# Keys and values of attention 2 made beside the sort and loaded ready-made

### What is the reference?

```python
x = x + L0_xattn(layernorm(x), ctx_1024)   # 16 heads of 8, position bias
x = x + L0_ffn(layernorm(x))               # 15 experts, top 3, and a shared expert
x = x + L1_xattn(layernorm(x), ctx_1024)   # the one below
x = x + L1_ffn(layernorm(x))               # 16 experts, top 2, and a shared expert

def _L1_xattn_ref(decoder_hidden_state, encoder_hidden_state, wq, bq, wk, bk, wv, bv, wo, bo):
    q = jnp.einsum('bqe,hed->bhqd', decoder_hidden_state, wq) + bq[None, :, None, :]
    k = jnp.einsum('bke,hed->bhkd', encoder_hidden_state, wk) + bk[None, :, None, :]
    v = jnp.einsum('bke,hed->bhkd', encoder_hidden_state, wv) + bv[None, :, None, :]
    scores = jnp.einsum('bhqd,bhkd->bhqk', q, k) * scale
    attn = jax.nn.softmax(scores, axis=-1)
    ctx = jnp.einsum('bhqk,bhkd->bhqd', attn, v)
    return ctx.transpose(0, 2, 1, 3).reshape(B, SQ, H * D) @ wo + bo
```

### Which lines change?

A new function, `second_keys`, makes the keys and values of attention 2 for two context groups in each of the 16 turns of the sort. Its pieces are put between the sort's own instructions on TensorE, ScalarE and VectorE, and SP stores the finished `kstage` (512 KB) and `vst` (512 KB, with its constant columns) of each group to memory. In the diff `now` and `was` are the first context group of this turn and the second one of the turn before. The sort's gate and up results of the shared expert have one bank each instead of two, since the other halves now hold the context's work. Attention 2 no longer loads, turns or projects the context: four DMAs load a group's keys into `kst` and one loads its values into `vst`. Not shown are the other waits and counts that follow from this: attention 2's ScalarE and VectorE steps without the key and value pieces, and the pages' semaphores, which are now the sort's and count on.

```diff
@@ attention, sync: spread_keys @@
-            at_least(sp, k_staged, h.times(2, 2))
-            stand_alone(sp, mem)
+            if not layer:
+                at_least(sp, k_staged, h.times(2, 2))
+                stand_alone(sp, mem)
             at_least(sp, scores_done, h.times(2 * AT, -2 * AT))
             stand_alone(sp, mem)
             for h4 in range(HQ):
                 rows = slice(32 * h4, 32 * h4 + 32)
+                if layer:
+                    sp.dma_start(mem.kst[rows, h.u, h4, :, :].bitcast(F32).rearrange("p j t -> p (j t)"),
+                                 image_of(keys[rows], h)).then_inc(k_spread[h.u], 16)
+                    continue
                 sp.dma_start(mem.kst[rows, h.u, h4, :, :].bitcast(F32), mem.kstage[rows, :, :].bitcast(F32))\
                     .then_inc(k_spread[h.u], 16)
+
+        def load_values(h):
+
+            at_least(sp, pv_done, h.times(AT, -AT))
+            stand_alone(sp, mem)
+            sp.dma_start(mem.vst[:, h.u].rearrange("p n d -> p (n d)"), image_of(vals, h)).then_inc(v_loaded[h.u], 16)
 
...
+            for s, v in x_ready["keys"]:
+                sp.wait_ge(s, v)
             for h in (first, first + 1):
                 load_x(h)
-                load_ctx(h)
+                spread_keys(h)
+                load_values(h)
             return
         if layer:
             keep_sum(first)
             if exists(g + 3):
                 if not layer:
                     load_x(g + 3)
-                load_ctx(g + 3)
+                    load_ctx(g + 3)
             if exists(g + 3) and layer:
                 keep_sum(g + 3)
-            if exists(g + 1):
+            if exists(g + 1) and not (layer and exists(g + 1) and not exists(g + -1)):
                 spread_keys(g + 1)
+                if layer:
+                    load_values(g + 1)
...
@@ attention, tensor: transposes, stack, step @@
+            if layer:
+                at_least(pe, xcT_ready, h.times(1))
+                for t in range(AT):
+                    last = nc.tensor.transpose(tp_v[:, t * P:(t + 1) * P], mem.xn[:, h.u, t, :], mem.ident[:])
+                last.then_inc(tr_done, 1)
+                return
...
-            if n == 0:
+            if n == 2 * layer:
...
             if exists(g + 1):
-                stack(g + 1, 0)
+                stack(g + 1, 2 * layer)
             if exists(g + -2):
                 project_o(g + -2)
-            if exists(g + 1):
+            if exists(g + 1) and not layer:
                 project_v(g + 1)
                 stack(g + 1, 1)
             if exists(g + -1):
                 values(g + -1, 1)
-            if exists(g + 1):
+            if exists(g + 1) and not layer:
                 stack(g + 1, 2)
...
+def second_keys(nc, sem, mem, dram):
+
+    loaded, turned, copied = [sem(f"ctx_loaded{u}") for u in range(2)], sem("c_turned"), sem("c_copied")
+    w_loaded, tr_done, qk_done, v_done, v_ready = (sem(n) for n in ("w_loaded", "tr_done", "qk_done", "v_done", "v_ready"))
+    projected, high_ready, low_ready, stacked, staged = (sem(n) for n in ("c_projected", "c_hi", "c_lo", "c_stacked", "k_staged"))
+    pv_done, spread_before = sem("pv_done"), sem("k_spread1")
+    keys_stored, vals_stored = sem("keys_stored"), [sem(f"vals_stored{u}") for u in range(2)]
+    value_bank, key_bank = mem.banks[0][:, 512:1024], mem.banks[1][:, 512:1024]
+    turned_ps, values_ps = value_bank[:, 0:AN], value_bank[:, AN:2 * AN]
+    cT, hi_lo = mem.oT, mem.qk[:, :, AN:2 * AN]
+    ct = dram["ctx"].rearrange("(g t p) d -> p g t d", t=AT, p=P)
+
+    def sync(sp, what, c):
+        if what == "weights":
+            sp.wait_ge(qk_done, AG)
+            sp.wait_ge(v_done, AG)
+            sp.dma_start(mem.wk[:], dram["wk1"]).then_inc(w_loaded, 16)
+            sp.dma_start(mem.wv[:], dram["wv1"]).then_inc(w_loaded, 16)
+            sp.dma_start(mem.bqk[:], dram["bqk"]).then_inc(w_loaded, 16)
+            sp.dma_start(mem.bv[:], dram["bv"].to_broadcast([P, D])).then_inc(w_loaded, 16)
+        if what == "load" and c < AG:
+            if c < 2:
+                sp.wait_ge(tr_done, AG)
+            else:
+                sp.wait_ge(turned, c - 1)
+            sp.dma_start(mem.ctx[:, c % 2], ct[:, c, :, :]).then_inc(loaded[c % 2], 16)
+        if what == "store_values":
+            sp.wait_ge(v_ready, AG + c + 1)
+            sp.dma_start(dram["vals"][c * P:(c + 1) * P, :], mem.vst[:, c % 2].rearrange("p n d -> p (n d)"))\
+                .then_inc(vals_stored[c % 2], 16)
+        if what == "store_keys":
+            sp.wait_ge(staged, 2 * (AG + c + 1))
+            sp.dma_start(dram["keys"][c * P:(c + 1) * P, :], mem.kstage[:].bitcast(F32).rearrange("p j t -> p (j t)"))\
+                .then_inc(keys_stored, 16)
+
+    def tensor(pe, what, c):
+        if what == "turn":
+            pe.wait_ge(loaded[c % 2], 16 * ((AG + c) // 2 + 1))
+            pe.wait_ge(v_ready, AG + c)
+            for t in range(AT):
+                last = nc.tensor.transpose(turned_ps[:, t * P:(t + 1) * P], mem.ctx[:, c % 2, t, :], mem.ident[:])
+            last.then_inc(turned, 1)
+        if what == "values":
+            if c == 0:
+                pe.wait_ge(w_loaded, 16 * 9)
+            pe.wait_ge(copied, c + 1)
+            for b in range(2 * AT):
+                for h2 in range(2):
+                    last = nc.tensor.matmul(values_ps[h2 * S:(h2 + 1) * S, b * 64:(b + 1) * 64], cT[:, b * S:(b + 1) * S],
+                                            mem.wv[:, h2 * 64:(h2 + 1) * 64], start=True, stop=True)
+            last.then_inc(v_done, 1)
+        if what == "project":
+            pe.wait_ge(copied, c + 1)
+            pe.wait_ge(staged, 2 * (AG + c))
+            nc.tensor.matmul(key_bank[:, 0:AN], mem.wk[:], cT[:], start=True, stop=True).then_inc(projected, 1)
+        if what in ("stack0", "stack1"):
+            n = int(what[-1])
+            if n == 0:
+                pe.wait_ge(high_ready, c + 1)
+                pe.wait_ge(low_ready, c + 1)
+            else:
+                pe.wait_ge(staged, 2 * (AG + c) + 1)
+            for jj in range(2):
+                for part in range(2):
+                    last = nc.tensor.matmul(key_bank[:, jj * AN:(jj + 1) * AN], mem.stack[:, 1, part, 2 * n + jj, :],
+                                            hi_lo[:, part, :], start=(part == 0), stop=(part == 1))
+            last.then_inc(stacked, 1)
+
+    def scalar(act, what, c):
+        if what == "copy":
+            act.wait_ge(turned, c + 1)
+            if c:
+                act.wait_ge(projected, c)
+                act.wait_ge(v_done, AG + c)
+            nc.scalar.copy(cT[:], turned_ps).then_inc(copied, 1)
+        if what == "high":
+            act.wait_ge(projected, c + 1)
+            if c:
+                act.wait_ge(stacked, 2 * c)
+            nc.scalar.activation(hi_lo[:, 0, :], key_bank[:, 0:AN], ACT.Identity, bias=mem.bqk[:, 1:2]).then_inc(high_ready, 1)
+        if what in ("stage0", "stage1"):
+            n = int(what[-1])
+            act.wait_ge(stacked, 2 * c + n + 1)
+            if n == 0 and c:
+                act.wait_ge(keys_stored, 16 * c)
+            if n == 0 and not c:
+                act.wait_ge(spread_before, 16 * HQ * (AG // 2))
+            nc.scalar.copy(mem.kstage[:, 2 * n:2 * n + 2, :].rearrange("p j t -> p (j t)"), key_bank[:, :]).then_inc(staged, 1)
+
+    def vector(dve, what, c):
+        if what == "low":
+            dve.wait_ge(high_ready, c + 1)
+            nc.vector.scalar_tensor_tensor(hi_lo[:, 1, :], key_bank[:, 0:AN], mem.bqk[:, 1:2], hi_lo[:, 0, :].bitcast(F32),
+                                           ALU.add, ALU.subtract).then_inc(low_ready, 1)
+        if what == "place":
+            dve.wait_ge(v_done, AG + c + 1)
+            if c < 2:
+                dve.wait_ge(pv_done, AT * AG)
+            else:
+                dve.wait_ge(vals_stored[c % 2], 16 * (c // 2))
+            for h2 in range(2):
+                part = slice(h2 * S, (h2 + 1) * S)
+                src = values_ps[part].rearrange("p (b n d) -> p b n d", b=2 * AT, n=HP)
+                to = mem.vst[part, c % 2, :, h2 * DH:(h2 + 1) * DH].rearrange("p (b n) d -> p b n d", b=2 * AT)
+                bias = mem.bv[part, h2 * 64:(h2 + 1) * 64].rearrange("p (n d) -> p n d", n=HP)
+                last = nc.vector.tensor_tensor(to, src, bias.unsqueeze(1).to_broadcast([S, 2 * AT, HP, DH]), ALU.add)
+            last.then_inc(v_ready, 1)
+
+    done = [(keys_stored, 16 * AG)] + [(s, 16 * (AG // 2)) for s in vals_stored]
+    return dict(sync=sync, tensor=tensor, scalar=scalar, vector=vector), done
+
+
...
     gu01, gu23, misc, y0, xt_ps, tail = mem.banks
-    gate_ps = [gu01[:, 0:512], gu01[:, 512:1024]]
-    up_ps = [gu23[:, 0:512], gu23[:, 512:1024]]
+    gate_ps, up_ps = gu01[:, 0:512], gu23[:, 0:512]
...
@@ expert_sort, tensor @@
-        def gate_up(g, b):
+        def gate(g, b):
             pe.wait_ge(xT_ready, g + 1)
```

(127 more changed lines are left out.)

70 lines of the change are left out of this document (36 added, 34 removed).

### Where does the old version spend its time?

How to read it: one execution, slowest core, us unless ns; L and a number is a source line. 1 busy time by engine, 2 the same in 40 slices (tenths; PEclk the granted TensorE clock), 3 DMA queues, 4 the chain that set the end, 5 groups by cost and what they waited for, 6 DMA issues and landing times. The chain is left out here.

```text
span 1793.4 us, 42510 instructions
## 1 busy us (share of the span) xinstructions
PE 1569.1 (87%) x13077; PEld 1222.5 (68%) x13077; DVE 1278.4 (71%) x3581; ACT 1056.9 (59%) x1906; POOL 946.0 (53%) x1075
## 2 busy tenths in 40 slices
PE   7999999976766749999658999999779999999998
PEld 6888888853333425555347888888667777777776
DVE  3999999976555515544248999998767878787775
ACT  3777777753333315555347777788655665656564
POOL 4444444427777753333366666665135655555554
PEclk9999999998677769999869999999979999999999
DMA  2433334432222237777435555555410101010100
GB/s 80 101 95 94 94 98 101 124 124 85 84 84 71 79 109 209 212 210 212 154 97 127 135 134 137 139 139 133 118 52 19 37 18 36 18 35 18 35 12 24
DMA packets 173371, 173.91 MB, mean 97 GB/s; under 512 B 20912, under 2 KB 137264, under 8 KB 173008
## 3 DMA queue, kind: packets, MB, share of 16 engines
q1 hardware_dynamic: 157008, 135.10, 27.2%
q0 software_dynamic: 16256, 37.51, 7.7%
HBM read 85.24 MB, written 53.74 MB: 77 GB/s over the span
## 5 line engine op out<-in xcount | busy, mean ns | idle before, releaser
L1560 POOL TENSOR_TENSOR ff_hl<-probs,ff_hh 128x512 fp32r<-128x512 f32 x128 | 166.5, 1301 | 199.0 <-ACT ff_hh L1264 199.0
L426 PE MATMUL bank<-qk,wd 128*128 128x256 f32 x1024 | 192.4, 311 | 36.1 <-DVE qk L705 26.2
L889 POOL DMA_INDIRECT parts<-paged,slot_now x192 | 185.7, 967 | 66.8 <-issue 53.3
L1949 POOL DMA_INDIRECT sorted<-s_xn,s_posu x192 | 186.7, 972 | 64.5 <-issue 56.8
L426 PEld LDWEIGHTS bank<-qk,wd 128*128 128x128 f32 x1024 | 142.0, 195 | 60.5 <-issue 34.6
L452 PE MATMUL bank<-kst,qst 128*128 128x256 f32 x1024 | 157.5, 297 | 6.7 <-DVE probs L743 4.0
L580 ACT ACTIVATE probs<-probs 128x1024 f32<-128x1024 f32 x128 | 137.7, 1076 | 36.8 <-DVE probs L743 29.8
L1258 ACT ACTIVATE probs<-bank 128x512 f32<-128x512 f32 x176 | 105.2, 598 | 89.8 <-PE bank L1130 86.7
L452 PEld LDWEIGHTS bank<-kst,qst 128*128 128x128 f32 x1024 | 137.8, 193 | 11.3 <-issue 7.7
L587 ACT COPY probsT<-bank 128x512 f32<-128x512 f32 x256 | 138.9, 600 | 8.6 <-PE bank L465 4.1
L570 ACT CAST kstage<-bank 128x512 fp32r<-128x512 f32 x128 | 75.4, 589 | 107.1 <-PE bank L426 106.8
(11 more groups left out here) (261 smaller groups left out, 4375.7 us busy)
## 6 DMA issues: line engine op xcount, KB each, us to landing
kst<-kstage SPq DMA_DIRECT2D x256, 128.0 KB
p_x<-sorted SPq DMA_DIRECT2D x62, 256.0 KB, 2.7
paged<-p_y SPq DMA_DIRECT2D x62, 256.0 KB, 3.6
p_w<-in_wpage POOLq DMA_DIRECT2D x62, 194.0 KB, 3.6
ctx<-in_ctx SPq DMA_DIRECT2D x64, 128.0 KB
x<-xnew SPq DMA_DIRECT2D x64, 128.0 KB, 2.0
x<-in_x SPq DMA_DIRECT2D x32, 128.0 KB, 2.5
xres<-in_x SPq DMA_DIRECT2D x32, 128.0 KB, 2.4
```

Of the source, the lines that this page charges most:

```text
L426: last = nc.tensor.matmul(out, mem.stack[:, i, part, 2 * (n % 2) + jj, :], mem.qk[:, part, i * AN:(i + 1) * AN], start=(part == 0), stop=( ...
L889: nc.gpsimd.indirect_dma_start(out=mem.parts[:, h.u, t, k, :], out_offset=None, in_=dram["paged"], in_offset=bass.IndirectOffsetOnAxis(ap= ...
L1560: nc.gpsimd.tensor_tensor(hl[b % LAG], hid[:, n], hh[b % LAG].bitcast(F32), ALU.subtract).then_inc(h_lo, 1)
L1949: nc.gpsimd.indirect_dma_start(out=dram["sorted"], in_=xn[:, g % RING, t, :], in_offset=None, out_offset=bass.IndirectOffsetOnAxis(ap=posu ...
```

### What were the times without the change?

| | |
|---|---|
| time before, median of 3 runs | 1795.24 us (1794.63 to 1801.25) |
| the profiled execution, its own time | 1795.12 us |
| its span in the trace | 1793.4 us |
| TensorE busy, share of the span | 1569.1 us, 87% |
| VectorE | 1278.4 us, 71% |
| ScalarE | 1056.9 us, 59% |
| GpSimd | 946.0 us, 53% |
| mean granted TensorE clock | 0.937 of full speed |

### Faster or slower?

About level: a run takes 0.35% more time than it did.

The kernel after takes 1801.2 us (median of 20 runs, 1795.72 to 1806.66), before 1795.33 us (20 runs). The ratio is 1.0035, 95% interval [1.0026, 1.0044]: slower by a third of a per cent. The profiled execution of after took 1806.66 us, which is 5.5 us above its median, so differences between the two traces add up to some 12 us and not to 6.

What follows compares the result with a forecast made beforehand. The prediction took VectorE to bound attention 2 and a 19 us chain through the engines, above the scatters' 15.2, to bound the sort's turn. Sum: 1795 - 47 + 60 = 1808 us, range 1765 to 1835.

Steps and rivals of the forecast that it cites:

- Attention 2 gains 47 us, since VectorE becomes its bound: Attention 2: VectorE becomes the bound, 10.0 us a group, 1.5 us less, over 32 groups 47 us.
- The added work is no filler: Sort: key stack and next group's work wait behind the row placing; about 4 us added, turn 19 us, above scatters' 15.2.
- The loop through the other engines: Sort before the change: the path of a turn through the engines other than GpSimd, put at about 13 us.
- Fifteen turns cost 55 us: Sort: turns of 19 us instead of the scatters' 15.2 us cost 55 us over fifteen turns.
- The second bank and the value write: Sort turn, one bank for gate and up: 1.4 us before the second product, 0.9 us for the value write.
- About 5 us for the page table: Between sort and pages: the page table now waits for the last keys, about 5 us.
- The loads of the values mostly hide: Attention 2: the 512 KB of values now loaded per group should mostly hide.
- the first, that the scatters keep the pace: Sort: added work fits into the waits, nearly all of attention 2's gain stays, about 1750 us.
- The second, a turn of 17 us at 1775 us: Sort: a turn of 17 us instead of 19 would come out near 1775 us.

### Why the forecast of a slight loss was right in direction and twice too large

The main cause of the measured 6 us of loss is the place of one VectorE instruction. In each turn of the sort, VectorE made the low part of the keys behind the normalising and the row placing, though nothing in it needs them. TensorE stood 2.3 us for it, VectorE then 2.2 us for the back transposes behind the key stack, and the turn went from a mean of 16.3 us to one of 19.3 (13 turns, from one making of GpSimd's scales to the next: 399.66 to 611.27 us before, 399.91 to 650.40 after). With that one instruction of 0.48 us moved ahead, and all else kept, the turn was 16.3 us again and the kernel took 1752.24 us against 1801.2: of the 48 us that attention 2 gains, 43 are then kept.

Point by point, each step of the forecast first:

- **Attention 2 gains 47 us, since VectorE becomes its bound.** The size is right: 48.4 us between its first gather and its last exponential (417.3 to 368.9), and 10.2 us a group where 10.0 were estimated. VectorE is the fullest engine after, busy 17.9 of 20 us; it was 17.8 before, beside TensorE's 18.6. That it alone sets the pace was argued and not tested. Its longest wait there is for the reload of x, 12.6 us in 21.5 groups.
- **The added work is no filler, since the low part stands behind the row placing and the first stack waits for it: a turn of 19 us.** Right, and shown by moving it: TensorE's wait for it fell from 24.5 us in 180 us to 1.9 us in 140 us. The mean turn was 19.3 us. That it came so near is partly luck. The loop through the other engines was put at about 13 us, as 15.2 us less a wait of 2.4 us. Both were off: the turn before was 16.3 us, and the wait of 21.4 us fell in seven turns and not nine, 3.1 us each. The difference, 13.2 us, is nearly the same.
- **Fifteen turns cost 55 us.** This is the step that failed: the term was mis-sized, and 38.8 us were measured, 13 turns by 3.0 us. The turn before was taken as 15.2 us, twelve scatters of 1.27 us. But GpSimd also makes the scales of each group between the scatters, 1.04 us, and from one to the next the turn was 16.3 us. In the kernel before:

```profile
415.86 1.04 POOL L1933 TENSOR_TENSOR s_rstd<-s_veps,minus_half 128x4 f32<-128x4 f32 x1
...
432.16 1.04 POOL L1933 TENSOR_TENSOR s_rstd<-s_veps,minus_half 128x4 f32<-128x4 f32 x1
```

So the forecast's loss was 1.1 us a turn too large, 14 us over 13 turns. And the end of the sort lost nothing: from the last scales to the last scatter it took 42.0 us before (611.27 to 653.3) and 41.7 after (650.40 to 692.1), where the forecast counted two turns more at 3.8 us, 8 us. The turn after was 0.3 us longer than the 19 us of the forecast, 4 us in all. From 57 us, which is 15 turns by 3.8, that leads to 39.

- **The second bank and the value write add 2.3 us more a turn.** What they cost in after is not separated. With only the low part moved both were still there, VectorE still waited for the values (19.9 us from 500 to 640 us, 22.3 in after), and the turn was 16.3 us, the pace of the scatters. So in that order they cost nothing. But the room is used up: of VectorE's wait for the scales, 3.1 us a turn before, nothing was left.
- **About 5 us for the page table.** Too small: from the last scatter to the first page it took 21.9 us instead of 6.5, 15.4 more. Of these, 8.7 were not the keys at all: three small loads that the table needs were issued behind the last key store, and with them issued early the stretch was 13.2 us.
- **The loads of the values mostly hide.** True inside attention 2: from 1020 to 1240 us no engine is listed as waiting for the loaded keys or values. But the first two groups' keys and values, 2 MB, were queued ahead of the last page stores, and VectorE waited 10.2 us for one of those (5.9 before), so the pages took 6.5 us more, which the forecast did not have. With the two queue orders mended the kernel took 1783.81 us, and the pages, from the first transpose to the first gather, 224.8 us instead of 233.4 (226.9 before). The Trainium skill says in "DMA: Bandwidth & Descriptors", section "Queues, rings and completion order", that each DMA engine consumes descriptors in ring order; the trace agrees, as the store issued behind those loads held up the copy by 10.19 us, and no copy waited for a store once the loads were issued behind it.

In the profiled execution the losses come to 60.7 us where 60 were forecast. That is luck: the sort's term was 16 us too large, the page table's 10 too small, and 6.5 us in the pages were missing. The timed median is 5.5 us below that execution, so the measured loss is 6 us and not 12. Where those 5.5 us lie is not known, since one trace of after is kept. A second trace with the same order of work on the sort's compute engines, that of the mended queue orders, has 294.3 us from the first scatter to the last, against 296.8 in after and 258.4 before; so the sort's loss itself differs by 2.5 us between these two.

Of the forecast's two other ways, the first, that the scatters keep the pace and the time is about 1750 us, is what the kernel with the one instruction moved shows: 1752.24 us. The second, a turn of 17 us at 1775 us, leaves out the 5 us for the page table; with them its sum is 1780.

The rival cause, that 1 MB of stores per context group slows the sort, is excluded: with the one instruction moved all stores were still there, and the turn was that of before. And with the stores kept and the work that makes keys and values left out, the kernel took 1752.97 us, and the last scatter came at 654.1 us, before at 653.3. That TensorE's amount of work sets the turn is excluded too, by the run with the one instruction moved, which has the same matmuls. TensorE's granted clock rose with that move, from 0.86 to 0.93 on average from 400 to 640 us, and its share in the gain is open.

### What carries over to other kernels?

Work put into a loop that another engine paces is free only as far as its order allows: for each added instruction ask what stands ahead of it on its engine without being needed, and who waits for it. Take the pace of the loop from two equal instructions a turn apart in the timeline, not from a sum over one line, and count the turns that it holds for. Where work and stores are moved to an earlier stage, read the DMA queue's order at both ends too: a load needed next must not stand behind a store that waits, nor a store that frees a buffer behind loads that can come later.

### What did the runs show of the hardware?

TensorE ran at both of its levels within one turn of the sort. In the kernel after, behind 2.31 us of idle time, the four stack matmuls took 1.19 us, the back transposes 1.05 and the next stack 1.23. In the kernel with the one instruction moved, the same groups took 0.71, 0.60 and 0.74 us in the turn at 532 us, together 1.42 us less: of TensorE's two levels these are 1.2 and 2.4 GHz.

The idle time alone does not explain it. In the kernel with the instruction moved, a stack took 0.71 us at 516.25 us, and the next one of the same turn was slow, behind 0.24 us of idle time:

```profile
517.64 1.22 PE L1687 MATMUL bank<-qk,wd 128*128 128x256 f32 x4 [0.24 <-ACT kstage L1710]
```

In that kernel the granted clock was 0.83 to 1.00 of full speed in stretches of 20 us from 400 to 640 us, in the kernel after 0.83 to 0.91. Nor did slow matmuls always cost time: in the kernel with the instruction moved, the stacks at 500.28 and 502.15 us took 1.19 and 1.23 us, and the two turns from one placing of rows to the next, at 502.32, 518.29 and 534.43 us, took 16.0 and 16.1 us. So why moving one instruction gave 3.0 us a turn, where 2 to 2.5 were expected of it, stays open.

Where TensorE had next to nothing to do the clock was low, and where it was full the clock was high. In the kernel before it was busy 0.59 of 20 us from 640 to 660 us, between the sort and the pages, with a granted clock of 0.50; from 700 to 720 us, in the pages, it was busy all 20 us, with 1.00. The Trainium skill, "TensorE: Matmul & The Clock Gate", section "Part 1: The HAM clock gate", says that the throttled state is the default and that activity releases it; these two rows agree.
